# A perceiver layer on one core: late tables, 66-row score operands, weights prepared in another order, key copies ahead of loads, and 20 spare products at the start

## The chip, the cores and the metric

The kernel runs on one core of a Trainium2 chip. The metric is the device time of one execution, in microseconds. A core has five engines with queues of their own: TensorE (PE in the profile, its weight loads PEld), VectorE (DVE), ScalarE (ACT), GpSimd (POOL) and SyncE (SP). Here SP and, at the start, ACT issue the DMA transfers.

## The reference, cut to what matters

```
x = x + xattn(ctx, layernorm(x), mask)   # 256 latents attend to 4096 context rows and to themselves
x = x + attn(layernorm(x))               # delta rule: triangular solve, then scores; then an MLP
x = x + ffn(layernorm(x))                # 8 experts, top 1, capacity
# xattn
xn = layernorm(x_ctx) ; ln = layernorm(latents)
q  = ln @ Wq.T
kv = concat([xn @ Wkv.T, ln @ Wlkv.T])   # 4096 + 256 keys and values, 4 heads of 64
qn = rmsnorm(q) * SCALE ; kn = rmsnorm(k)
out = softmax(mask(qn @ kn.T)) @ v ; return out @ Wo.T + bo
```

The context is 4096 x 192, the latents are 256 x 256. Everything is float32 at the inputs and the output.

## The kernel before, in words

The program has three stages. **Keys and values**: the context is taken in 16 groups of 256 rows (g = 0 to 15), and the latents themselves make a 17th. **Attention**: 34 steps of two groups and heads each make scores, exponentials and weighted values. **The rest**: the delta rule, the MLP and the experts.

*Before the first group.* The layer norm of the context is folded into the weights: `wc` is Wkv times the norm's gain (L821, from `colc`, a small table of gains and offsets cut in three blocks of channels and held in two lanes of 64 partitions), less the mean over the channels (L830, which needs a product from PE, `cmean_mm`). `bfree` (L824) and a product with it give `bw`, what the offsets add. On DVE the latents' own norm (`norm`, L786 to L803) stands between `bfree` and L830; its power of -0.5 comes from POOL (L454). After L830 DVE takes the statistics of context group 0 and turns the mask into float16 (L940), and only then the first keys out of PSUM (L881).

*One group.* SP loads its rows (`ctxn`, for the statistics) and its transposed rows in two lanes (`ctxt`, for the product). PE multiplies (`keys_values`, L1292, 24 records). DVE scales the keys (L881), ACT scales the values (L578), squares (L609), makes high parts (L602, L587), and POOL scales to unit length (L484) and makes low parts (L479, L490). PE transposes the key pairs two groups later (L1374), ACT stores them into `keyB` (L618). The upper 64 partitions of a key need a copy at partitions 0 to 63: SP sends that copy as a DMA (`copy_high`, L368, R<-R) into `keyA`. Four groups later PE multiplies head 0 of `keyA` with the queries (`first_scores`, L1382), and DVE takes the maxima (L912).

*SP's order.* SP executes its queue in order, waits included. `reload(g, s)` waits for the statistics of group g, issues `ctxn` of group g+2 (L359), waits for the product of group g, and issues the two `ctxt` transfers of g+2 (L353). `copy_high(g)` waits for `keyB` of group g and for the landing of the copy before (L366, L367), then issues L368. In the loop the order is `reload(g)`, then `copy_high(g-3)`. At the start SP issues two loads of Wkv (L372), eight of the small table (L376 to L379) and the context groups 0 and 1, while ACT issues x, two parts of `rowv` (rows of gains and biases, broadcast to 128 partitions), two parts of `cst` (identity, triangle, counts), the mask and three small tables.

*Zero rows.* The key operand `keyA` and the query operands `qT_max`, `qT_exp` have 66 used rows: 64 channels, a row of ones for the shift, a row for the mask. The products take all 128 partitions, and POOL clears the rest with three memsets (L461 to L463), the last over 128 x 8704 values of R.

*Queries.* `latent_queries` on PE gives q in PSUM (bank 4). ACT squares it and copies it, DVE makes the factor (L836 to L839), POOL multiplies twice (L470, L472), DVE splits it into float16 parts (`q_split`, L844 to L848), PE transposes (`turn_q`), DVE stores (`q_store`, L853, L854).

*Spare products.* `keep_clock(n, bank)` issues n products of 128 x 256 float16 whose result nobody reads.

Of the kernel before, what the change touches and what calls it, by code (L numbers as in the profile page):

```python
# [84 lines left out]
def perceiver_layer(nc, x, ctx, ctxT, mask, wkvT, wqT, wlkvT, woT, gates, lrw, outw, w1, w2, gateT, wi, wo,  # L85
                    rows, cols, cols_ctx, consts, levels, key_ones, out):
    with ExitStack() as stack:
# [254 lines left out]
        lane = (slice(0, CK), slice(CK, P))  # L342

        @block.sync
        def _(sp):
# [34 lines left out]
            load_ctx(0, 0)  # L380
            load_ctx(1, 1)
            sp.dma_start(wq, v(wqT, "(k p) n -> p k n", k=2)).then_inc(sem("latent_weights_in"), 16)
            sp.dma_start(wl, v(wlkvT, "(k p) n -> p k n", k=2)).then_inc(sem("latent_weights_in"), 16)
            for g in range(4):
                reload(g, g % 2)
                if g == 0:

                    sp.wait_ge(sem("rows_clear"), 1)
# [4 lines left out]
                if g == 3:  # L393
                    copy_high(0)
# [7 lines left out]
            sp.dma_start(keyA[0:DH, :, NCTX:], keyB[0:DH, :, NCTX:]).then_inc(sem("latent_high"), 16)  # L402

# [35 lines left out]
        def _(pool):  # L439
# [11 lines left out]
            def power(job):  # L451
# [47 lines left out]
            for g in range(7):  # L499
                pool_step(g, g % 2)  # L500
# [21 lines left out]

            for k in range(DUOS):
                prob_low(k)


            power(R_DN)
            power(R_DN1)
# [238 lines left out]
        def _(dve):  # L767
# [174 lines left out]
            for g in range(7):  # L942
# [5 lines left out]
                if g == 4:  # L948
                    q_store()
# [845 lines left out]
```

## Time and profile before

| | |
|---|---|
| runs shown | 298.45, 298.9, 301.5 us; median 298.9 |
| profiled execution | 299.93 us, span 298.1 us |
| PE, DVE, ACT, POOL busy | 247.0, 178.3, 159.2, 140.6 us |
| granted TensorE clock | mean 0.977; 0.5 from about 35.3 to 42.1, 223.0 to 226.4 and 236.7 to 240.1 us, else recorded as 1.00 |
| share of the chain that ended last | PE 43%, DVE 19%, ACT 12%, DMA 10% |
| stages (us from the span's start) | 0 to 26 start, to 96 keys and values, to 108 latents' own, to 180 attention, to 298 the rest |

The span is what the profiler saw of the engines; some 1.8 us of the execution lie around it. Busy shares are means over stages with different limits, so each stage is read by itself.

### The profile page before, as it was taken

What the parts mean: (1) busy time and instruction counts of PE and PEld (TensorE: products, weight loads), DVE (VectorE), ACT (ScalarE), POOL (GpSimd) and SP (SyncE); (2) the same over time, 40 slices, a digit from 0 to 9 for tenths busy, and PEclk for the clock granted to TensorE, in tenths of its full rate; (3) what the DMA queues carried; (4) which work ended last, traced back from release to release, by engine and by line L of the source; (5) the groups of instructions that cost most, each with busy time, mean ns of one, the idle gap of its engine ahead of it and who ended that gap; (6) DMA issues with size and microseconds to landing.
All of it is one profiled execution on the core that took longest, in us unless ns stands there. A gap on an engine that the chain in (4) does not pass through costs nothing.

```text
span 298.1 us, 6331 instructions
## 1 busy us (share of the span) xinstructions
PE 247.0 (83%) x2274; PEld 187.0 (63%) x2274; DVE 178.3 (60%) x487; ACT 159.2 (53%) x312; POOL 140.6 (47%) x138
## 2 busy tenths in 40 slices
PE   0099199889988889999999988899679699999985
PEld 0077077656666658899897767678457454554652
DVE  0289596977666888889895326487463728322102
ACT  1014559898888869999999990211000313332311
POOL 2085858787778458778788880380020500000000
PEclk9999869999999999999999999999998889999999
DMA  7962616666653149327090626990000002276501
GB/s 221 288 162 63 161 31 169 176 164 168 163 155 80 37 152 393 148 65 239 7 291 6 220 83 215 395 395 1 0 3 0 0 0 55 88 271 222 184 31 35
DMA packets 35122, 41.26 MB, mean 138 GB/s; under 512 B 2965, under 2 KB 31381, under 8 KB 34965
## 3 DMA queue, kind: packets, MB, share of 16 engines
q1 hardware_dynamic: 33640, 38.49, 42.2%
q10 hardware_dynamic: 1456, 2.44, 2.5%
q8 instruction: 16, 0.26, 0.4%
q14 instruction: 10, 0.07, 0.1%
HBM read 38.53 MB, written 0.26 MB: 130 GB/s over the span
## 4 chain that ended last, share of the span: by engine, by line
PE 43%; DVE 19%; ACT 12%; DMA 10%; issue 6%; SPq 4%; POOL 4%; DVEq 0%; POOLq 0%; ACTq 0%
DMA R<-R 8%; PE banks L1285 7%; PE banks L1706 6%; ACT S L677 6%; PE banks L1292 6%; PE banks L1667 5%; PE banks L1382 3%; ACT banks L685 3%; PE banks L1483 2%; DMA small<-in_cols_ctx_dram 2%; PE banks L1457 2%; SPq L353 2%; PE banks L1458 2%; DVE S L940 2%; PE banks L1299 2%
## 5 line engine op out<-in xcount | busy, mean ns | idle before, releaser
L520 POOL TENSOR_TENSOR S<-S 128x768 f16<-128x768 f32 (+1 forms) x34 | 54.9, 1615 | 14.2 <-ACT S L681 14.2
L1292 PE MATMUL banks<-S 64*128 64x256 f32 x384 | 47.5, 397 | 1.1 <-issue 1.0
L912 DVE TENSOR_REDUCE S<-banks 128x2 f32<-128x512 f32 (+1 forms) x68 | 45.9, 684 | 2.4 <-PE banks L1382 1.1
L1292 PEld LDWEIGHTS banks<-S 64*128 64x128 f32 x384 | 37.9, 195 | 8.1 <-issue 4.0
L677 ACT ACTIVATE S<-banks 128x1024 f16<-128x1024 f32 x34 | 35.4, 1040 | 3.0 <-PE banks L1458 2.9
L1457 PE MATMUL banks<-S,R 128*128 128x256 f16 x136 | 31.5, 272 | 2.5 <-DVE S L1013 1.6
L1458 PE MATMUL banks<-S,R 128*128 128x256 f16 x136 | 31.5, 272 | 0.0
L1285 PE MATMUL banks<-S 128*128 128x256 f32 (+3 forms) x112 | 27.1, 390 | 4.4 <-DVE S L1058 1.8
L1382 PE MATMUL banks<-R,S 128*128 128x256 f16 (+1 forms) x134 | 25.4, 273 | 5.0 <-DMA R<-R 4.2
L454 POOL TENSOR_TENSOR rstd<-var_eps,mhalf 128x2 f32<-128x2 f32 x7 | 5.5, 794 | 50.9 <-DVE var_eps L794 50.9
L1483 PE MATMUL banks<-R,S 128*128 128x129 f16 x272 | 28.2, 220 | 1.4 <-POOL S L520 1.0
L479 POOL TENSOR_TENSOR S<-S 128x256 f16<-128x256 f32 x32 | 20.8, 671 | 14.4 <-ACT S L602 14.0
L681 ACT ACTIVATE S<-banks 128x768 f32<-128x768 f32 (+1 forms) x34 | 27.6, 810 | 0.0
L1486 PE MATMUL banks<-R,S 128*128 128x65 f16 x272 | 27.3, 192 | 0.0
L1483 PEld LDWEIGHTS banks<-R,S 128*128 128x128 f16 x272 | 24.2, 97 | 2.9 <-POOL S L520 1.2
L1285 PEld LDWEIGHTS banks<-S 128*128 128x128 f32 (+1 forms) x112 | 19.6, 186 | 9.7 <-ACT S L569 4.4
L1013 DVE TENSOR_TENSOR S<-banks,S 128x256 f16<-128x256 f32 (+1 forms) x34 | 14.9, 439 | 17.2 <-ACT banks L685 12.6
L1486 PEld LDWEIGHTS banks<-R,S 128*128 128x128 f16 x272 | 24.0, 98 | 0.3
L569 ACT ACTIVATE S<-banks 128x256 f32<-128x256 f32 (+2 forms) x7 | 2.8, 399 | 37.7 <-PE banks L1273 25.9
L490 POOL TENSOR_TENSOR R<-S,R 128x512 f16<-128x512 f32 (+1 forms) x17 | 19.2, 1127 | 3.8 <-DVE R L971 2.7
L881 DVE SCALAR_TENSOR_TENSOR S<-banks,small,S 128x256 f32<-128x256 f32 x32 | 14.0, 479 | 8.5 <-PE banks L1292 8.3
L1706 PE MATMUL banks<-R,S 128*64 128x256 f32 x160 | 18.4, 382 | 0.0
(216 smaller groups left out, 474.5 us busy)
## 6 DMA issues: line engine op xcount, KB each, us to landing
R<-in_wo_dram SPq DMA_DIRECT2D x11, 1024.0 KB, 5.7
S<-in_ctxT_dram SPq DMA_DIRECT2D x32, 192.0 KB, 3.5
R<-in_wi_dram SPq DMA_DIRECT2D x6, 1024.0 KB, 11.8
wi_res<-in_wi_dram SPq DMA_DIRECT2D x5, 1024.0 KB, 8.8
S<-in_ctx_dram SPq DMA_DIRECT2D x16, 192.0 KB, 2.5
R<-R SPq DMA_DIRECT2D x16, 128.0 KB, 2.7
rowv<-in_rows_dram ACTq DMA_DIRECT2D x1, 1280.5 KB, 7.4
S<-in_gates_dram SPq DMA_DIRECT2D x1, 768.0 KB, 4.4
```

The costliest lines, as they stand in the source:

```text
L520: pool.tensor_tensor(p_lo[:, k % PV_RING, 0:n], prob[:, k % PROB_RING, 0:n], p_hi[:, k % PV_RING, 0:n], ALU.subtract).then_inc(sem("plo0_d ...
L677: act.activation(p_hi[:, k % PV_RING], both, ACT.Exp, scale=1.0 / (RANGE * RANGE)).then_inc(sem("exp_high"), 1)
L681: act.activation(prob[:, k % PROB_RING, 0:n], both[:, 0:n], ACT.Exp, scale=1.0 / (RANGE * RANGE)).then_inc(sem("exp_done"), 1)
L912: dve.tensor_reduce(pmax[:, :, bass.ds(i, 1)], v(bank[banks + s], "p (a k) -> p a k", a=2), AX.X, ALU.max).then_inc(sem("max_done"), 1)
L1285: ins = pe.matmul(dst, lhsT[k], rhs[k], start=k == 0, stop=k == n - 1)
L1292: ins = pe.matmul(dst[l], stationary[half, k], moving[half, k], start=k == 0, stop=k == NCK - 1)
L1382: ins = pe.matmul(bank[banks + s][:, a * T:(a + 1) * T], qT_max[:, h, a * P:(a + 1) * P], keyA[:, h, bass.ds(i * PAIR, PAIR)], start=True, ...
L1457: pe.matmul(into[:, t * T:(t + 1) * T], keyA[:, h, at], qT_exp[:, h], start=True, stop=False)
L1458: ins = pe.matmul(into[:, t * T:(t + 1) * T], keyB[:, h, at], qT_hh[:, h], start=False, stop=True)
L1483: pe.matmul(bank[4 + h % 2][:, a * VD:a * VD + VL + DH], p_hi[:, s, at], values[:, 0:VL + DH], start=i == 0 and t == 0 and a == 0, stop=la ...
L1486: ins = pe.matmul(bank[4 + h % 2][:, a * VD:a * VD + VL], p_lo[:, s, at], values[:, 0:VL], start=False, stop=last, skip_group_check=True)
L1706: ins = pe.matmul(bank[p % 2][at:at + W, 0:C], hT[:, p % 2, i, at:at + W], wo_of(e)[:, i], start=i == 0, stop=i == IT - 1)
```

## The change

1. **Tables.** The later part of `rowv`, the later part of `cst` and three small tables are no longer issued by ACT at the start, but by SP behind the last key copy. POOL's product of the gains waits for the first part of `rowv` alone; adding `bo` to x moves from before the attention steps into their middle.
2. **Small table.** Its eight transfers on SP become four, and two of 128 partitions are issued by ACT ahead of everything. SP issues `wq` between context groups 0 and 1, and `wl` three groups later.
3. **66 rows.** The score products take rows 0 to 65 of `keyA`, `qT_max`, `qT_exp`; the three memsets and the wait `rows_clear` go.
4. **Order of the preparation.** DVE takes the latents' statistics before the weights are there, and L830's subtraction comes ahead of the latents' last scaling. PE issues 20 spare products first. The transposes of the latents stand in the middle of group 0's product. ACT makes `bw` ahead of the first deviation.
5. **Queries.** DVE multiplies q by its factor straight from PSUM; POOL multiplies once, inside group 1's step. `q_store` comes one group earlier.
6. **Key copies.** `copy_high(g-3)` comes ahead of `reload(g)`.
7. **The end.** POOL waits for the second norm's rows before it adds x1 and xm, and for `sel_done` before it adds x2 and xn. `keep_clock` is 28 for 22, 18 for 10, and a new one of 5.

```
             for half in lane:
                 at = half.start
-                sp.dma_start(colc[half, 0], cols_ctx[0:CK, 0:3]).then_inc(sem("wc_in"), 16)
                 sp.dma_start(colc[at:at + 32, 1], cols_ctx[CK:, 0:3]).then_inc(sem("wc_in"), 16)
                 sp.dma_start(colc[at + 32:at + CK, 1], cols_ctx[0:32, 1:4]).then_inc(sem("wc_in"), 16)
-                sp.dma_start(colc[half, 2], cols_ctx[32:, 1:4]).then_inc(sem("wc_in"), 16)
...
             with sp.Fori(2, NCP // 2 - 1) as it:
                 for s in range(2):
+                    copy_high(2 * it + s - 3)
                     reload(2 * it + s, s)
-                    copy_high(2 * it + s - 3)
...
+            sp.dma_start(rowv[:, early:], rows[early:].partition_broadcast(P)).then_inc(sem("tables_in"), 16)
+            sp.dma_start(cst[:, C_TRI:], consts[:, C_TRI:]).then_inc(sem("tables_in"), 16)
...
-            pool.memset(qT_max, 0.0)
-            pool.memset(qT_exp, 0.0)
-            pool.memset(per_head_room[:, :, 0:NKEY // 2], 0.0).then_inc(sem("rows_clear"), 1)
-
             pool.wait_ge(sem("lat_done"), H2)
-            pool.wait_ge(sem("tables_in"), 80)
+            pool.wait_ge(sem("rows0_in"), 16)
...
-            pool.wait_ge(sem("qr_ready"), 1)
-            pool.tensor_tensor(heads8(qn), heads8(qf), per_head(qr), ALU.mult).then_inc(sem("pool_link"), 1)
-            pool.wait_ge(sem("pool_link"), 2)
-            pool.tensor_tensor(heads8(qn), heads8(qn), gqk.unsqueeze(1).to_broadcast([P, 2 * HEADS, DH]), ALU.mult
-                               ).then_inc(sem("qn_ready"), 1)
+            def query_gain():
+                pool.wait_ge(sem("pool_link"), 1)
+                pool.wait_ge(sem("q_scaled"), 1)
+                pool.tensor_tensor(heads8(qn), heads8(qf), gqk.unsqueeze(1).to_broadcast([P, 2 * HEADS, DH]), ALU.mult
+                                   ).then_inc(sem("qn_ready"), 1)
...
+                if k == DUOS // 2:
+                    pool.wait_ge(sem("tables_in"), 80)
+                    pool.tensor_tensor(xbuf[:], xbuf[:], row2("bo"), ALU.add).then_inc(sem("bias_added"), 1)
...
+            pool.wait_ge(sem("nrm_done"), 2 * H2)
             pool.tensor_tensor(x1, x1, xm, ALU.add).then_inc(sem("res_ready"), 1)
...
             pool.wait_ge(sem("xn_ready"), 2)
+            pool.wait_ge(sem("sel_done"), 2)
             pool.tensor_tensor(x2xn, x2[:], xn, ALU.add).then_inc(sem("x2xn_ready"), 1)
...
+            act.dma_start(colc[:, 0], cols_ctx[0:CK, 0:3].unsqueeze(0).to_broadcast([2, CK, 3])
+                          ).then_inc(sem("wc_in"), 16)
+            act.dma_start(colc[:, 2], cols_ctx[32:, 1:4].unsqueeze(0).to_broadcast([2, CK, 3])
+                          ).then_inc(sem("wc_in"), 16)
...
+                dve.tensor_tensor(heads8(qf), heads8(bank[4]), per_head(qr), ALU.mult).then_inc(sem("q_scaled"), 1)
...
-                if g == 4:
+                if g == 3:
                     q_store()
...
+            pe.wait_ge(sem("pool_consts"), 1)
+            for _ in range(20):
+                pe.matmul(bank[0][:, 0:2 * P], ones16[:], ones[:].bitcast(F16), start=True, stop=True)
...
-                    ins = pe.matmul(bank[banks + s][:, a * T:(a + 1) * T], qT_max[:, h, a * P:(a + 1) * P],
-                                    keyA[:, h, bass.ds(i * PAIR, PAIR)], start=True, stop=True)
+                    ins = pe.matmul(bank[banks + s][:, a * T:(a + 1) * T], qT_max[0:KR, h, a * P:(a + 1) * P],
+                                    keyA[0:KR, h, bass.ds(i * PAIR, PAIR)], start=True, stop=True)
...
-            keep_clock(22, bank[2])
+            keep_clock(28, bank[2])
             turn((bank[0], bank[1]), tok, "tok_done", 0, "nT_mm")
+            keep_clock(5, bank[3])
             moved("nT*_done", 3)
             by_token(bank[2], tokT, gt_sb[:], "logit_mm")
-            keep_clock(10, bank[3])
+            keep_clock(18, bank[3])
```

**DVE before the first keys.** `small` holds `colc`, `wi_res` the raw weights, the latents and `bfree`, `S` the prepared weights and the mask. Before:

```order
L821 TENSOR_SCALAR S<-wi_res,small 128x256 [waits wc_in,pool_consts,dve_link]
...
L824 TENSOR_SCALAR wi_res<-ones,small 128x128 [waits wg_done]
...
L786 BN_STATS stats<-xbuf 128x6 [waits rows0_in,x_in,bfree_done]
...
L794 TENSOR_SCALAR var_eps<-mv 128x2 [waits dve_link]
L798 SCALAR_TENSOR_TENSOR wi_res<-xbuf,mv,rowv 128x256 x2
L803 SCALAR_TENSOR_TENSOR wi_res<-wi_res,rstd,rowv 128x256 [waits rstd_ready,dve_link]
...
L830 TENSOR_TENSOR S<-S,banks 128x768 [waits cmean_mm]
L860 BN_STATS small<-S 128x6 [waits ctx_in0,wprep_done]
```

After:

```order
L826 BN_STATS stats<-xbuf 128x6 [waits x_in,pool_consts,dve_link]
...
L831 TENSOR_SCALAR var_eps<-mv 128x2 [waits dve_link]
L835 TENSOR_SCALAR S<-wi_res,small 128x256 [waits wc_in,var_ready]
...
L838 TENSOR_SCALAR wi_res<-ones,small 128x128 [waits wg_done]
...
L842 SCALAR_TENSOR_TENSOR wi_res<-xbuf,mv,rowv 128x256 [waits rows0_in]
...
L846 TENSOR_TENSOR S<-S,banks 128x768 [waits cmean_mm,dve_link]
L850 SCALAR_TENSOR_TENSOR wi_res<-wi_res,rstd,rowv 128x256 [waits rstd_ready,wprep_done]
```

The statistics of the latents now stand ahead of the wait for `wc_in`, and their last scaling behind the subtraction.

**SP in the loop over the groups.** `S<-in_ctx_dram` and `S<-in_ctxT_dram` are the loads, R<-R is the key copy; ISA and REGISTER_ALU rows are waits and counters. Before:

```order
L359 DMA S<-in_ctx_dram 128x2x192
L353 ISA
L353 DMA S<-in_ctxT_dram 64x3x256 x2
L366 ISA
L368 ISA
L368 REGISTER_ALU
L368 DMA R<-R 64x4x256
```

After:

```order
L369 DMA R<-R 64x4x256
L359 REGISTER_ALU
L360 ISA
L360 DMA S<-in_ctx_dram 128x2x192
L354 ISA
L354 DMA S<-in_ctxT_dram 64x3x256 x2
```

The copy, with its two waits, now stands ahead of both loads of a step.

## Rows read from the trace of the kernel before

**Rows 1.** The chain of waits in order of time: start us, us, what

```profile
6.29 6.84 DMA small<-in_cols_ctx_dram
...
18.07 0.87 DVE S L830
...
26.27 0.89 DVE S L881 x2
...
39.96 0.89 DVE S L881 x2
```

**Rows 2.** DMA issues, 0 to 14 us: times issued, KB each, median us to landing

```profile
rowv<-in_rows_dram ACTq DMA_DIRECT2D x1, 1280.5 KB, 7.4
...
xbuf<-in_x_dram ACTq DMA_DIRECT2D x1, 256.0 KB, 3.0
```

**Rows 3.** Timeline, 18 to 48 us: start us, us, engine, line, operation, idle before

```profile
18.81 7.35 POOL L463 MEMSET R<- 128x8704 f32 x1
...
20.31 5.93 DVE L940 TENSOR_SCALAR S<-S 32x128 f16<-32x128 uint8 x1
...
47.90 0.88 DVE L881 SCALAR_TENSOR_TENSOR S<-banks,small,S 128x256 f32<-128x256 f32 x2 [0.97 <-PE banks L1292]
```

**Rows 4.** PE groups, 14 to 17, 25 to 30, 37.8 to 42.8: busy us, mean ns

```profile
L1285 PE MATMUL banks<-S,wi_res 128*128 128x256 f32 x6 | 2.9, 660 | 14.2 <-DVE S L821 14.2
...
L1292 PE MATMUL banks<-S 64*128 64x256 f32 x46 | 5.2, 381 | 0.0
...
L1292 PE MATMUL banks<-S 64*128 64x256 f32 x24 | 4.9, 590 | 0.0
```

**Rows 5.** PE's waits, 20 to 96 us: us in total, times, longest

```profile
PE banks L1382 <- DMA R<-R: 3.1, 5, 0.7
```

**Rows 6.** Timeline, 86 to 96 us, two groups of the loop

```profile
86.97 0.84 ACT L578 ACTIVATE S<-banks,small 128x256 f32<-128x256 f32 x2 [1.13 <-PE banks L1292]
87.04 1.30 SPq L353 DMA_DIRECT2D S<-in_ctxT_dram  x2
...
90.82 0.82 ACT L578 ACTIVATE S<-banks,small 128x256 f32<-128x256 f32 x2
...
91.94 0.39 PE L1382 MATMUL banks<-R,S 128*128 x2 [0.60 <-DMA R<-R]
...
95.23 0.88 DVE L881 SCALAR_TENSOR_TENSOR S<-banks,small,S 128x256 f32<-128x256 f32 x2 [1.17 <-PE banks L1292]
```

**Rows 7.** DMA issues, 60 to 90 us

```profile
S<-in_ctxT_dram SPq DMA_DIRECT2D x14, 192.0 KB, 3.5
```

**Rows 8.** Groups, 104 to 180 us: busy us, mean ns, idle before

```profile
L520 POOL TENSOR_TENSOR S<-S 128x768 f16<-128x768 f32 x33 | 54.2, 1644 | 14.2 <-ACT S L681 14.2
...
L1382 PEld LDWEIGHTS banks<-R,S 128*128 128x128 f16 x106 | 8.3, 97 | 2.9 <-DMA R<-R 1.3 <-DVE S L912 1.0
...
L1401 PEld LDWEIGHTS banks<-R,S 64*128 64x128 f16 x2 | 0.1, 94 | 0.6 <-ACT R L618 0.6
```

**Rows 9.** Timeline, 220 to 241 us

```profile
220.45 1.26 POOL L542 TENSOR_TENSOR S<-S 128x512 f32<-128x512 f32 x1
220.58 1.80 DVE L803 SCALAR_TENSOR_TENSOR S<-S,rstd,rowv 128x256 f32<-128x256 f32 x2 [0.27 <-POOL rstd L454]
...
223.49 3.42 PE L1285 MATMUL banks<-S 128*128 128x256 f32 x8 [0.61 <-DVE S L1058]
...
227.58 1.96 PE L1285 MATMUL banks<-S 128*128 128x256 f32 x8 [0.67 <-DVE S L1141]
...
232.07 0.88 DVE L803 SCALAR_TENSOR_TENSOR S<-S,rstd,rowv 128x256 f32<-128x256 f32 x2 [0.27 <-POOL rstd L454]
...
235.57 1.26 POOL L548 TENSOR_TENSOR S<-xbuf,S 128x512 f32<-128x512 f32 x1
...
235.75 1.12 DVE L1164 SCALAR_TENSOR_TENSOR rt<-rt,cst 128x16 f32<-128x16 f32 x1
...
237.49 3.16 PE L1299 MATMUL banks<-ones,id 128*128 128x256 f16 x16
```

More of the change, by code:

```diff
@@ L342, in perceiver_layer @@
         lane = (slice(0, CK), slice(CK, P))
+        early = ROW["bo"][0]
         @block.sync
@@ L499, in _ @@
             for g in range(7):
-                pool_step(g, g % 2)
+                if g == 1:
+                    value_low(0, 0)
+                    low(0, 0)
+                    query_gain()
+                    scale_keys(1, 1)
+                else:
+                    pool_step(g, g % 2)
             with pool.Fori(0, 4) as it:
@@ L650, in _ @@
                     act.activation(qsq, bank[4], ACT.Square).then_inc(sem("q_sq"), 1)
-                    act.activation(qf, bank[4], ACT.Copy)
                     act.wait_ge(sem("q_ss"), 1)
@@ L818, in _ @@
             dve.wait_ge(sem("pool_consts"), 1)
-            dve.wait_ge(sem("wc_in"), 160)
+            dve.wait_ge(sem("x_in"), 16)
+            for a in range(2):
+                ins = dve.bn_stats(stats[:, a], xbuf[:, a])
+            link(ins)
+            for a in range(2):
+                ins = dve.bn_aggr(mv[:, a], stats[:, a])
+            link(ins)
+            link(dve.tensor_scalar(var_eps[:, 2 * R_LAT:2 * R_LAT + 2], mv[:, :, 1], 1.0 + LN_EPS, LN_EPS * LN_EPS,
+                                   ALU.mult, ALU.add), "var_ready")
+            dve.wait_ge(sem("wc_in"), 128)
             for k in range(NCK):
@@ L824, in _ @@
                 ins = dve.tensor_scalar(bfree[:, k], ones[:], colc[:, k, 2:3], None, ALU.mult)
-            link(ins, "bfree_done")
-            dve.wait_ge(sem("x_in"), 16)
+            ins.then_inc(sem("bfree_done"), 1)
             dve.wait_ge(sem("rows0_in"), 16)
-            norm(xbuf, lat, R_LAT, "ln_l_g", "ln_l_b", "lat_done", twice=True)
+            for a in range(2):
+                ins = dve.scalar_tensor_tensor(lat[:, a], xbuf[:, a], mv[:, a, 0:1], row("ln_l_g"),
+                                               ALU.subtract, ALU.mult)
+            link(ins)
             dve.wait_ge(sem("cmean_mm"), 1)
@@ L831, in _ @@
                  "wprep_done")
+            dve.wait_ge(sem("rstd_ready"), R_LAT + 1)
+            for a in range(2):
+                dve.scalar_tensor_tensor(lat[:, a], lat[:, a], rstd[:, 2 * R_LAT + a:2 * R_LAT + a + 1],
+                                         row("ln_l_b"), ALU.mult, ALU.add).then_inc(sem("lat_done"), 1)
             def q_norms():
@@ L947, in _ @@
                     q_split()
-                if g == 4:
+                if g == 3:
                     q_store()
@@ L1326, in latent_queries @@
                 turn(bank[5], lat, "lat_done", 0, "lnT_mm")
+            def latent_queries():
                 pe.wait_ge(sem("lnT_done"), 1)
-                pe.wait_ge(sem("latent_weights_in"), 32)
+                pe.wait_ge(sem("latent_weights_in"), 16)
                 by_token(bank[4], lnT, wq, "q_raw_mm")
@@ L1340, in turn_q, with keys_values @@
                 ins.then_inc(sem("qT_mm"), 1)
-            def keys_values(g, s):
+            def keys_values(g, s, between=None):
                 if not (isinstance(g, int) and g < 2):
@@ L1350, in keys_values @@
                                    ctxt[:, s, :, t * P:(t + 1) * P], wc)
+                    if t == 0 and between is not None:
+                        between()
                 ins.then_inc(sem("kv_mm"), 1)
@@ L1371, in turn_keys @@
                     pe.wait_ge(sem("keyB_done"), 16 * (g - 1))
+                if isinstance(g, int) and g == 0:
+                    pe.wait_ge(sem("q_scaled"), 1)
                 for h in range(HEADS):
@@ L1419, in _ @@
             for g in range(7):
-                pe_step(g, g % 2)
                 if g == 0:
+                    keys_values(0, 0, latents_turned)
                     latent_queries()
+                else:
+                    pe_step(g, g % 2)
                 if g == 3:
@@ L1456, in scores @@
                         at = slice(i * PAIR + t * P, i * PAIR + (t + 1) * P)
-                        pe.matmul(into[:, t * T:(t + 1) * T], keyA[:, h, at], qT_exp[:, h], start=True, stop=False)
+                        pe.matmul(into[:, t * T:(t + 1) * T], keyA[0:KR, h, at], qT_exp[0:KR, h], start=True, stop=False)
                         ins = pe.matmul(into[:, t * T:(t + 1) * T], keyB[:, h, at], qT_hh[:, h],
```

32 lines of the change are left out of this document (13 added, 19 removed).

## The prediction, written before the changed kernel was run

> **What bounds the kernel now.** I read first the chain of waits in order of time, because the stages have different limits. Its start is DMA: the last transfer of the small table is issued at 6.29 and lands 6.84 later, at 13.13 [rows 1]. Nothing else of size runs on DVE or PE before. Then the chain goes through DVE, and the striking piece is the mask's conversion L940: 5.93 us for 32 x 128 elements, after which the first keys leave PSUM at 26.27 [rows 1, 3]. From there I follow one kind of event, DVE's first L881 of a group: group 0 at 26.27, group 2 at 39.96 [rows 1], group 4 at 47.90 [rows 3], group 15 at 95.23 [rows 6]. So the last eleven groups take (95.23 - 47.90) / 11 = 4.30 us each, while the first four take 5.4.
>
> The timeline of two groups [rows 6] shows why 4.30: ACT goes from 86.97 to 90.82, 3.85, without a pause, but in every second group it waited 1.13 for PE's product, and PE had waited 0.60 for the key copy. PE's waits hold 3.1 us of this [rows 5]. In the attention stage ACT's exponentials set the pace and POOL is idle 14.2 us over 33 steps, 0.43 a step [rows 8]. The last stage is a chain of small dependent steps, with a few lengthened ones [rows 9].
>
> **The small table (parts 1 and 2).** Four of SP's eight issues go, at about half a microsecond each: the first stood at 2.20 and the last at 6.29 [rows 1], some 0.58 apart, so the last of four starts at about 3.95. What is left is the landing. The 6.84 was among 1280.5 KB of late rows, which themselves took 7.4 [rows 2]; x, alone ahead in its queue, took 3.0 [rows 2]. Those bound it: 3.95 + 3.0 = 6.95 and 3.95 + 6.84 = 10.8. The large tables no longer compete, so I take the near end plus a quarter of a microsecond, 7.2: **-5.9**. A page has a lower price: the Trainium skill, "DMA: Bandwidth & Descriptors", Anatomy of one DMA, gives a fixed cost of about 2.0 us for a transfer that GpSimd issues. By that the table would be there at 5.95 and the sum would be 1.25 us lower; no row shows so short a landing while others load.
>
> **From the table to the first keys (parts 3 and 4).** Before, this takes 26.27 - 13.13 = 13.1. Call the table's landing T. After, on DVE: three scalings 0.9 (to T+0.9), three `bfree` 0.7 (to T+1.6), the latents' first scaling 0.9 (to T+2.5), the subtraction at 0.87 [rows 1] (to T+3.45), with the product `cmean` beside it if TensorE is at 2.4 GHz. On PE: `cmean` to T+2.4, `bfree`'s product to T+3.8, half of group 0's product (1.43) to T+5.3, the latents' transposes 0.66 to T+5.95, the other half to T+7.4. (Durations without a group here are those of the same instructions in the timeline before; 24 records took 2.86 at the higher clock.) DVE meanwhile scales the latents (T+4.4), takes group 0's statistics and converts the mask (T+6.1). First keys at T+7.45 = 14.65, where 26.27 stood: **-11.6** in all, of which 5.9 is counted.
>
> Two choices are in this. First, L940. It ended at 26.24, the memset of R at 26.16 (18.81 + 7.35) [rows 3]: I read its 5.93 as waiting for the memset and take 0.2 without it; the other end is that it is slow by itself. If it were, keys would start at about T+11.8, 4.3 later. The Trainium skill's "GPSIMD Engine Reference", Specifications, says that GpSimd shares its SBUF interfaces with VectorE, with contention for Vector instructions in a 2-port mode or with two SBUF inputs; by that rule the wait goes with the memset, and the sum stands. Second, the clock. The first products took 660 ns a record where later ones of like size took 381, and 590 where the granted clock was 0.5 (the 1.2 GHz level) [rows 4]; the profile records 1.00 there, and I believe the durations. The 20 spare products run from about 2.1 on, so PE has worked before T, and I take the higher level. The other end is no help: `cmean` would end 1.3 later and group 0's product 2.07 longer (4.93 for 2.86).
>
> **Queries (part 5).** Group 0's step on DVE grows by the product from PSUM, 0.7. POOL's one multiplication now stands behind the low part of group 0, which needs ACT's high part in group 1's step. I get group 1's keys at T+13.15, POOL's multiplication from T+16.7 to T+17.95 (1.26, as for L542's equal shape [rows 9]), `q_split` to T+21.5 (3.5, taken unchanged), group 2's keys at 28.7 for 39.96: -11.3, so **+0.3** is given back. From group 2 to 4 the order is the old one (low part, transposes, product): 7.94 again. PE is idle about 4.9 before group 4's product; if the clock falls there, 2.07 comes on top. I take it as not falling and keep it for the range. `q_store` (1.4) delays group 4 by 0.4 instead of group 5 by 1.3: **-0.5** after taking what PE would have waited anyway.
>
> **Key copies (part 6).** Bounds: gain nothing, or bring each step to ACT's 3.85 [rows 6], 11 x 0.45 = 5.0. But SP is one queue. The copy waits for ACT's store of group g-3, which ends 3.95 after ACT's step g-1 began, about when product g ends. Behind it stand 0.67 (the copy's issue), 0.45 (`ctxn`) and the two `ctxt` issues of 0.65; the second lands 3.5 after it starts [rows 7]. So the rows of group g+2 are there 0.1 + 0.67 + 0.45 + 0.65 + 3.5 = 5.4 after product g, and must be there two periods less 2.86 after it. That asks for a period of 4.1, or 4.2 with the copy's 128 KB ahead of them in the queue. I take 4.18: 11 x 0.12 = **-1.3**. What was PE's wait for the copy becomes PE's wait for `ctxt`.
>
> **66 rows.** A weight load of 128 rows takes 97 ns and one of 64 rows 94 [rows 8]. At most 3 ns a load, and ACT sets the pace there: nothing. The memsets' removal is counted above.
>
> **The bias in the middle of attention.** 1.26 on POOL, as the equal shape of L542 takes [rows 9]; POOL has 0.43 a step to spare and its result is used two steps later, so three steps absorb it. Zero; at most +1.3. The tables' 1.7 MB land behind the last copy and are needed 40 us later.
>
> **The end (part 7).** L803 took 1.80 beside POOL's L542 and 0.88 without [rows 9]: -0.9. L1164 took 1.12 beside L548 [rows 9]; its neighbours take 0.2: -0.9, of which the 18 spare products eat about 0.6 (18 x 0.108 end at 236.9). The product L1285 took 3.42 for the usual 1.96, 1.46 lost, and 16 spare ones took 3.16, where 22 take 2.56, which held the selection back 0.9 [rows 9]. With less idling before, I take half of the 1.46 and most of the 0.9: together -1.5. Sum **-2.7**, bounds -0.9 and -3.9.
>
> **Sum.** -5.9 - 5.7 + 0.3 - 0.5 - 1.3 - 2.7 = -15.8. The profiled execution had 299.93; that gives 284.1. The median of the runs is 1.0 lower (298.9), so the forecast for runs is **283.1 us**.
>
> **The rivals.**
> 1. *As forecast*: 0.55.
> 2. *Loads starve.* `ctxt` lands later than 3.5 because copy and loads now come in one burst. At a landing of 4.8 the period is about 4.6, worse than before: 11 x 0.42 = +4.6, **287.7**. For it: transfers took 6.8 and 7.4 in the crowded start [rows 1, 2]. Against: 3.5 was the median with the copy behind. 0.17.
> 3. *The loop reaches ACT's pace* and the clock holds at the end: 3.7 more in the loop, 1 more in the end: **278.4**. For it: ACT's 3.85 without pause [rows 6]. 0.16.
> 4. *L940 is slow by itself*: +4.3, **287.4**. Against: the two ends 0.08 apart. 0.05.
> 5. *The table lands no sooner after its issue* (6.8): +3.6, **286.7**. 0.04.
> 6. *Slower than before: TensorE stays at 1.2 GHz through the groups.* PE's work then is 4.93 a product instead of 2.86. 2.07 x 16 = 33 us, **316**. It decides from nine groups on (19 / 2.07). Against: from 42 to 223 us the granted clock was 1.00 with the same mix, and shorter steps leave less idling. 0.03, a third of it within 1%.
>
> About 1% (3 us) is what a measurement of this kernel tells from no change. Faster by more: 0.97; within: 0.01; slower: 0.02. The range leaves out the far half of case 3 and case 6: from 278.0 (case 3 with a little from T) to 288.5 (case 2 or 4 with 1 us of the clock).
>
> **What would show it.** The first TENSOR_SCALAR with `small` at 7 to 7.5; the mask's conversion at 0.2; L881's successor at 14 to 15.5, group 2's at 28 to 29.5, group 4's at 36 to 37.5; steps of 4.1 to 4.25, with PE waiting for `ctxt`, not for R<-R; the attention stage unchanged near 2.0 a step; the last stage 2 to 3 shorter. I'm wrong if the steps are longer than 4.3, if the early stage gives under 9 us, or if the clock drops between groups 2 and 4.

## The result, and the profile after

The changed kernel takes **290.75 us** (median; 289.93 to 291.74) against 298.68 (298.45 to 301.5) of the kernel before on the same chip: a ratio of 0.9715, 95% interval 0.9648 to 0.9782. The forecast was 283.1 with a range of 278.0 to 288.5, so the gain came, but at half its size, and the time lies above the range. The profiled execution took 291.12, its span is 289.3 us for 298.1.

Moments of one event each split the difference of the two spans. "First keys" is DVE's first L881, after L901; the first exponential is L677, after L682; "spare x12" is the start of the 12 spare products behind the attention steps; "selection" the start of the product of 128x512 float16 x8.

| stretch | before | after | difference | in my sum |
|---|---|---|---|---|
| start to the small table landed | 13.13 | 8.40 | -4.73 | -5.9 |
| to first keys of group 0 | 13.14 | 9.33 | -3.81 | -5.7 |
| to group 2 | 13.69 | 13.43 | -0.26 | +0.3 |
| to group 4 | 7.94 | 9.44 | +1.50 | -0.5 |
| to group 15 | 47.33 | 49.65 | +2.32 | -1.3 |
| to the first exponential | 14.45 | 14.51 | +0.06 | 0 |
| to spare x12 | 70.16 | 70.82 | +0.66 | 0 |
| to selection | 60.65 | 57.01 | -3.64 | -2.7 |
| to the end | 57.61 | 56.71 | -0.90 | 0 |

The chain of waits in order of time (start us, us, what), where [rows 1] showed 6.29 and 6.84, 26.27 and 39.96:

```profile
3.94 4.46 DMA small<-in_cols_ctx_dram
...
9.43 1.84 PE banks L1305 x6
11.27 4.15 PE banks L1312 x24
...
17.73 0.89 DVE S L901 x2
...
31.16 0.89 DVE S L901 x2
...
40.60 0.89 DVE S L901 x2
...
43.56 0.92 ACT R L624
44.62 0.67 SPq L369
45.51 0.44 SPq L360
46.14 0.61 SPq L354
46.86 3.73 DMA S<-in_ctxT_dram
50.63 4.57 PE banks L1312 x24
```

The table was issued at 3.94, as worked out (3.95), but landed 4.46 later, not 3.25. The last six rows are new and show one step of the loop: ACT stores keys (L624), SP may now issue the copy (L369), then the loads behind it in its queue (L360, L354), and PE starts when they have landed.

The timeline at the start (start us, us, engine, line, operation, idle before):

```profile
2.13 4.45 PE L1339 MATMUL banks<-ones 128*128 128x256 f16 x20 [2.13 <-POOL R L453]
...
9.43 1.84 PE L1305 MATMUL banks<-S,wi_res 128*128 128x256 f32 x6 [2.85 <-DVE S L835]
...
11.20 2.93 PE L1312 MATMUL banks<-wi_res 64*128 64x256 f32 x12
...
15.13 0.19 DVE L960 TENSOR_SCALAR S<-S 32x128 f16<-32x128 uint8 x1
...
34.74 1.04 PE L1402 MATMUL banks<-id,S 128*128 128x128 f16 x8 [4.59 <-POOL S L479]
35.57 1.91 PE L1362 MATMUL banks<-id,wi_res 128*66 128x128 f16 x16
```

The mask's conversion is 0.19 for 5.93 [rows 3]. The spare products are over at 6.58, PE stands idle 2.85, and `bfree`'s product takes 2.93 where the same 12 records take 1.57 in other runs below. Later PE waits 4.59 for POOL's low part, and the transposes of the queries take 1.91 instead of the 1.06 that a run below has. The table by stretches (us, PE, PEld, DVE, ACT, POOL busy and count, PEclk, DMA share, GB/s) says that these are stretches at the lower clock level (0.50, 1.2 GHz; the two 0.57 are means that take in some time at the higher level):

```profile
12.00:14.00 2.00, 2.00 (x12) 1.56 (x12) 1.93 (x7) 0.00 (x0) 0.32 (x1) 0.50 0.66 132
...
34.00:38.00 4.00, 3.25 (x28) 3.03 (x30) 3.04 (x13) 4.00 (x12) 3.82 (x6) 0.57 0.35 82
51.00:55.00 4.00, 4.00 (x24) 2.97 (x20) 0.57 (x4) 1.04 (x3) 2.81 (x4) 0.57 0.75 187
```

PE's waits, 20 to 92 us (us in total, times, longest), and SP's from 0 to 92. [rows 5] was a wait for the copy, 3.1 in all and 0.7 at most; that wait is gone, and a larger one for the transposed rows is there:

```profile
PE banks L1312 <- DMA S<-in_ctxT_dram: 7.4, 5, 3.1
PE banks L1402 <- POOL S L479: 6.6, 6, 4.6
...
SPq L369 <- ACT R L624: 17.9, 10, 5.4
```

Two of those waits in the timeline of PE:

```profile
50.63 4.55 PE L1312 MATMUL banks<-S 64*128 64x256 f32 x24 [1.82 <-DMA S<-in_ctxT_dram]
...
67.03 2.86 PE L1312 MATMUL banks<-S 64*128 64x256 f32 x24 [3.14 <-DMA S<-in_ctxT_dram]
```

At the end, against [rows 9]: L803 (now L808) never is 1.80, L1164 (now L1184) is 0.18 for 1.12, no product takes 3.42, and the 16 spare ones take 1.91 for 3.16.

```profile
216.32 0.88 DVE L808 SCALAR_TENSOR_TENSOR S<-S,rstd,rowv 128x256 f32<-128x256 f32 x2 [0.27 <-POOL rstd L458]
...
218.31 1.97 PE L1305 MATMUL banks<-S 128*128 128x256 f32 x8 [0.61 <-DVE S L1078]
...
229.12 0.18 DVE L1184 SCALAR_TENSOR_TENSOR rt<-rt,cst 128x16 f32<-128x16 f32 x1
...
230.42 1.91 PE L1319 MATMUL banks<-ones,id 128*128 128x256 f16 x16
```

### The profile page after: what moved, and what is told of

It reads as the page before. It is cut to its first block, busy times and chain, and to the rows that moved or that the text cites. A ratio compares the mean times of both kernels' runs of the same rounds, so it can differ in the third digit from the quotient of the medians.

```text
span 289.3 us, 6406 instructions
## 1 busy us (share of the span) xinstructions
PE 250.6 (87%) x2313; PEld 190.0 (66%) x2313; DVE 171.3 (59%) x488; ACT 158.7 (55%) x311; POOL 130.4 (45%) x134
## 4 chain that ended last, share of the span: by engine, by line
PE 50%; DVE 16%; ACT 13%; issue 7%; DMA 6%; SPq 3%; POOL 3%; DVEq 0%; ACTq 0%; POOLq 0%
PE banks L1305 8%; PE banks L1312 7%; PE banks L1737 6%; PE banks L1698 5%; ACT S L682 4%; DMA S<-in_ctxT_dram 4%; PE banks L1513 3%; PE banks L1410 3%; PE banks L1487 3%; PE banks L1488 3%; PE banks L1319 3%; ACT R L624 2%; ACT banks L690 2%; DVE S L932 2%; PE banks L1516 2%
## 5 line engine op out<-in xcount | busy, mean ns | idle before, releaser
L682 ACT ACTIVATE S<-banks 128x1024 f16<-128x1024 f32 x34 | 35.3, 1038 | 3.7 <-PE banks L1488 3.2
L1487 PE MATMUL banks<-S,R 66*128 66x256 f16 x136 | 32.0, 272 | 2.4 <-DVE S L1033 1.5
L1488 PE MATMUL banks<-S,R 128*128 128x256 f16 x136 | 32.1, 273 | 0.0
L1305 PE MATMUL banks<-S 128*128 128x256 f32 (+3 forms) x112 | 25.6, 374 | 4.0 <-DVE S L1078 1.8
L1410 PE MATMUL banks<-R,S 66*128 66x256 f16 (+1 forms) x134 | 25.3, 272 | 1.2 <-DMA R<-R 1.1
L1305 PEld LDWEIGHTS banks<-S 128*128 128x128 f32 (+1 forms) x112 | 18.4, 176 | 9.2 <-ACT S L575 3.5
L901 DVE SCALAR_TENSOR_TENSOR S<-banks,small,S 128x256 f32<-128x256 f32 x32 | 14.0, 480 | 14.6 <-PE banks L1312 14.5
L484 POOL TENSOR_TENSOR S<-S,small 128x512 f32<-128x512 f32 x16 | 16.7, 1044 | 8.1 <-DVE small L927 8.1
```

Source lines behind the costliest of these rows:

```text
L682: act.activation(p_hi[:, k % PV_RING], both, ACT.Exp, scale=1.0 / (RANGE * RANGE)).then_inc(sem("exp_high"), 1)
L1305: ins = pe.matmul(dst, lhsT[k], rhs[k], start=k == 0, stop=k == n - 1)
L1410: ins = pe.matmul(bank[banks + s][:, a * T:(a + 1) * T], qT_max[0:KR, h, a * P:(a + 1) * P], keyA[0:KR, h, bass.ds(i * PAIR, PAIR)], start ...
L1487: pe.matmul(into[:, t * T:(t + 1) * T], keyA[0:KR, h, at], qT_exp[0:KR, h], start=True, stop=False)
L1488: ins = pe.matmul(into[:, t * T:(t + 1) * T], keyB[:, h, at], qT_hh[:, h], start=False, stop=True)
```

## The experiments

Two questions came out of the table: what lengthened the loop (+2.32 for -1.3), and how much of the rest is the clock. All times are medians; the kernels ran on more than one chip, and each ratio is against runs of the kernel before on the same chip, so totals of different rows are best compared by their ratios. The columns on groups come from one profiled execution of each kernel. "Lag 5" means that head-0 scores stand five groups behind instead of four; "bias behind" and "all best" are experiments 10 and 11.

| kernel | us | ratio, 95% | group 0, 2, 4, 15 | 4 to 15 |
|---|---|---|---|---|
| after | 290.75 | 0.9648-0.9782 | 17.73, 31.16, 40.60, 90.25 | 49.65 |
| before, copies first | 299.35 | 0.9957-1.0042 | 26.34, 40.02, 47.96, 95.30 | 47.34 |
| before, 66 rows | 295.55 | 0.9833-0.9918 | 22.25, 36.65, 44.59, 91.54 | 46.95 |
| loads first | 288.61 | 0.9577-0.9716 | 17.06, 30.49, 39.79, 86.30 | 46.51 |
| 40 spare | 287.94 | 0.9562-0.9716 | 15.88, 29.30, 39.55, 86.34 | 46.79 |
| no spare | 290.76 | 0.9623-0.9772 | 17.06, 30.48, 41.04, 92.03 | 50.99 |
| old end | 293.32 | 0.9791-0.9892 | 17.36, 30.79, 41.27, 88.63 | 47.36 |
| loads first, lag 5 | 284.08 | 0.9478-0.9546 | 16.95, 30.38, 40.84, 82.95 | 42.11 |
| loads first, 40 spare | 287.77 | 0.9549-0.9659 | 15.74, 29.17, 39.62, 85.84 | 46.22 |
| copies first, lag 5 | 289.06 | 0.9610-0.9748 | 18.48, 31.90, 41.46, 87.54 | 46.08 |
| bias behind | 284.08 | 0.9456-0.9550 | 18.45, 31.89, 41.19, 82.96 | 41.77 |
| all best | 282.72 | 0.9406-0.9497 | 16.33, 29.75, 40.48, 83.70 | 43.22 |
| gap filled | 280.73 | 0.9380-0.9470 | 15.81, 29.23, 37.50, 79.37 | 41.87 |

**1. SP's order, undone in the changed kernel.**

```
-                    copy_high(2 * it + s - 3)
                     reload(2 * it + s, s)
+                    copy_high(2 * it + s - 3)
...                                       # likewise at g = 3
```

> The changed kernel with only SP's order in the groups put back: reload(g) ahead of copy_high(g-3), at g = 3 and in the loop. Theory A (the loads stand behind the copy's wait for ACT's store in SP's queue, and PE waits 7.4 us for them): PE's wait for the transposed rows falls below 1 us, its wait for the key copies comes back at about 3 us, groups 4 to 15 take 47.3 us as before instead of 49.7, total about 288.4 (2.3 less than 290.75). Theory B (the order costs nothing by itself; the loop is slower because the clock fell once and because copy and loads share one burst): at most the 1.7 us of the clock is won, PE still waits several us for the rows, total 289 to 291.

Measured 288.61, near the 288.4 of theory A. PE now waits for copies again (30 to 90 us) and no longer for the rows, in seven short waits instead of four long ones (6.7 in all), and no stretch of the loop is at the lower clock:

```profile
PE banks L1410 <- DMA R<-R: 4.4, 7, 1.1
```

**2. The same order put into the kernel before.**

> The kernel before with only the key copies moved ahead of the loads. Theory A: slower by 2 to 3 us (301 to 302) for PE's wait for the transposed rows, 5 to 8 us in place of 3.1 for the copies. Theory B: no difference within 1 us, or a gain up to 1.3 as predicted.

Measured 299.35, ratio 1.00: the loop takes 47.34 for 47.33, so theory B held here. The wait for the copy is replaced by one for the rows, of the same effect:

```profile
PE banks L1292 <- DMA S<-in_ctxT_dram: 6.8, 9, 1.2
```

So the order alone costs nothing there, and gains nothing. The interval of the totals (0.9957 to 1.0042, some 1.3 us each way) rules out theory A's loss of 2 to 3 us. My -1.3 lies at its edge; in the loop itself, where it should stand, nothing came. What differs in the changed kernel is that one wait reaches 3.1 and a stretch at the lower clock falls inside the loop.

**3. and 4. The number of spare products at the start: 40 and 0 for 20.**

```
-            for _ in range(20):
+            for _ in range(40):     # and range(0)
```

> The changed kernel with 40 spare products at the start instead of 20, so that PE works from 2.1 us until about the arrival of the small table at 8.4 to 9.4. If the clock that fell between 10.8 and 14.2 us is a matter of the idle 2.8 us ahead of it, the products with bfree take 1.4 instead of 2.9 us and the first keys come 1 to 1.5 us sooner (16.3 to 16.8 for 17.73); total 289.3 to 290. If the clock's fall has nothing to do with it, the first keys stay at 17.7 or come later by what the 40 products overrun.

> The changed kernel without the 20 spare products at the start. If they earn their place: the weights' products (1.84 and 2.93 us) run all at the lower clock, 2.9 and 2.9, and group 0's product at 2.5 to 3 instead of 1.5 a half: first keys 2 to 4 us later, total 292 to 294. If they only move the clock's fall: within 1 us of 290.75.

With 40 the first two products are short, and the first keys come at 15.88, 1.85 sooner:

```profile
9.07 1.56 PE L1305 MATMUL banks<-S,wi_res 128*128 128x256 f32 x6
...
10.56 1.57 PE L1312 MATMUL banks<-wi_res 64*128 64x256 f32 x12
```

With none they take 2.90 and 1.81, in sum as much as the 1.84 and 2.93 with 20, and the first keys come at 17.06. Part of these differences is the table's landing, which no product touches: DVE's first scaling started at 8.50 with 20, 8.14 with 40 and 7.80 with none. From there to the first keys it is 9.23, 7.74 and 9.26, so 40 products gain 1.5 and 20 gain nothing.

The loop's code is the same in the three, and yet it takes 46.79 with 40, 49.65 with 20 and 50.99 with none. "Old end" (experiment 5) has the changed kernel's 20 products and its loop, too. Stretches between group 4 and group 15 of 40, 20, none and of old end, in the columns of the table by stretches:

```profile
39.55:86.34 46.79, 39.89 (x376) 31.06 (x374) 34.90 (x121) 41.12 (x99) 36.18 (x43) 1.00 0.60 152
```

```profile
40.60:90.25 49.65, 41.51 (x376) 31.91 (x374) 34.90 (x121) 40.55 (x99) 35.56 (x43) 0.97 0.61 147
```

```profile
41.04:92.03 50.99, 43.13 (x376) 33.27 (x374) 34.94 (x122) 40.57 (x100) 35.66 (x43) 0.93 0.55 139
```

```profile
41.27:88.63 47.36, 39.97 (x376) 31.37 (x374) 34.89 (x121) 40.88 (x99) 35.92 (x43) 1.00 0.60 150
```

The granted clock is 1.00, 0.97 and 0.93: none, one and two stretches of 3.4 us. PE's busy time rises by 1.6 and 3.2 us. The longest wait for the transposed rows was 1.7, 3.1 and 3.1, and 1.9 in old end. So the long loop of the changed kernel goes with the clock falling inside it. The number of spare products does not decide that: with the same 20 and the same loop, one execution took 49.65 at 0.97 and the other 47.36 at 1.00. Without a fall this loop takes 46.8 to 47.4, and of the 3.1 by which experiment 1 shortened it only 0.3 to 0.9 is left for the order. What made the clock fall in some executions stays open. Whether a slow product makes the next wait long or the wait makes the clock fall these runs do not part: a wait of 1.82 stood before the product of 4.55 above, and one of 3.10 before such a product with none, but the wait of 3.14 was followed by one of 2.86.

**5. The end as it was** (part 7 undone).

```
-            pool.wait_ge(sem("nrm_done"), 2 * H2)
...
-            pool.wait_ge(sem("sel_done"), 2)
...
-            keep_clock(28, bank[2])
+            keep_clock(22, bank[2])
...
-            keep_clock(5, bank[3])
...
-            keep_clock(18, bank[3])
+            keep_clock(10, bank[3])
```

> The changed kernel with part 7 undone: POOL's two added waits taken out, and 22, 0 and 10 spare products in place of 28, 5 and 18. The last stage, from the spare products ahead of the output's transposes to the end, took 118.1 us before and 113.6 after. Theory A (part 7 is the whole of it): it is back at 118.1, total 4.5 above 290.75, 295.3. Theory B (the two contended VectorE operations are worth 1.8 and the rest is where the clock happens to fall): 115.4 to 116.5, total 292.5 to 293.5.

From spare x12 to selection it takes 60.63, against 57.01 with part 7 and 60.65 before: part 7 is worth 3.6 in the profiled executions. (Of the seven other kernels whose last stage is the changed one's, six take 56.98 to 57.01 here; "loads first" takes 58.26, with the clock at 0.70 from 203 to 206 us and 0.60 from 206 to 208.) The profiled execution as a whole took 293.2, only 2.1 above 291.12, because in it the loop, whose code is unchanged, took 47.36 for 49.65; the medians differ by 2.6, as theory B had it, and the stage by 3.6. The run puts back POOL's waits and the spare products together, and so does not say which of them kept the clock up. The two lengthened DVE instructions and the slow products are back:

```profile
214.54 1.26 POOL L548 TENSOR_TENSOR S<-S 128x512 f32<-128x512 f32 x1
214.67 1.80 DVE L806 SCALAR_TENSOR_TENSOR S<-S,rstd,rowv 128x256 f32<-128x256 f32 x2 [0.27 <-POOL rstd L458]
...
217.57 3.43 PE L1303 MATMUL banks<-S 128*128 128x256 f32 x8 [0.61 <-DVE S L1076]
...
229.67 1.26 POOL L554 TENSOR_TENSOR S<-xbuf,S 128x512 f32<-128x512 f32 x1
229.84 1.12 DVE L1182 SCALAR_TENSOR_TENSOR rt<-rt,cst 128x16 f32<-128x16 f32 x1
```

From selection to the end it takes 56.72, as after (56.71) and as "before, copies first" (56.75). The 57.61 of before is thus no part of the change: 0.9 of that one execution.

**6. 66 rows alone, in the kernel before.**

```
-            pool.memset(per_head_room[:, :, 0:NKEY // 2], 0.0).then_inc(sem("rows_clear"), 1)
...
-                    ins = pe.matmul(bank[banks + s][:, a * T:(a + 1) * T], qT_max[:, h, a * P:(a + 1) * P],
+                    ins = pe.matmul(bank[banks + s][:, a * T:(a + 1) * T], qT_max[0:KR, h, a * P:(a + 1) * P],
```

> The kernel before with part 3 alone: 66-row operands, without the three memsets and the waits for them. Theory A (the mask's conversion L940 only waits for the memset of R): it takes 0.2 us instead of 5.93, the first keys come at about 22 instead of 26.27, group 4 about 4 us sooner, total 294.5 to 295.5. Theory B (the conversion is slow by itself): first keys at 26.2, total within 1 us of before. On the attention stage, from the first exponential to the spare products behind it, 70.3 us before and 71.0 in the changed kernel: 70.3 if the added 0.7 is POOL's bias in its middle, 71.0 if it is the 66-row operands.

Measured 295.55, a ratio of 0.983 to 0.992: theory A held at the first keys (22.25), while at group 4 it is 3.3 us for the 4 expected.

```profile
20.50 0.19 DVE L934 TENSOR_SCALAR S<-S 32x128 f16<-32x128 uint8 x1
22.25 0.88 DVE L875 SCALAR_TENSOR_TENSOR S<-banks,small,S 128x256 f32<-128x256 f32 x2 [1.56 <-PE banks L1286]
```

The conversion waited for the memset: without it, it takes 0.19 and the first keys come 4.02 sooner. The attention stage shows something else. First exponential to spare x12 is 70.57 (105.66 to 176.23), for 70.16 before (the expectations say 70.3 and 71.0 where the table above has 70.16 and 70.82). Two exponentials of its middle, in the 66-row kernel and before:

```profile
128.54 1.02 ACT L672 ACTIVATE S<-banks 128x1024 f16<-128x1024 f32 x1
...
130.56 1.02 ACT L672 ACTIVATE S<-banks 128x1024 f16<-128x1024 f32 x1
```

```profile
136.43 1.02 ACT L677 ACTIVATE S<-banks 128x1024 f16<-128x1024 f32 x1
...
138.43 1.02 ACT L677 ACTIVATE S<-banks 128x1024 f16<-128x1024 f32 x1
```

A step is 2.02 to 2.03 for 2.00 to 2.01, over some twenty steps that also make PE's scores for the maxima; steps without them take 1.90 in both. The 66-row form costs 0.4. Records of either form take 272 to 273 ns, but their starts lie further apart: in such a step the eight score products for the exponentials, from the first's start to the start of the next product, take 0.87 to 0.88 before and 0.89 to 0.90 with 66 rows, in each of 17 steps. Why is open. The eight kernels that have 66 rows and bo's addition in the middle take 70.81 to 70.82, so a difference of 0.2 or 0.4 in this stretch is no chance.

**7. Loads first, and head-0 scores five groups behind instead of four.**

```
...
-                if has(g - 4, NPAIR) and not (isinstance(g, int) and g == 4):
-                    first_scores(g - 4, s)
+                if has(g - 5, NPAIR):
+                    first_scores(g - 5, 1 - s)
...                                       # DVE's maxima likewise
```

> The changed kernel with the loads ahead of the copies and the scores of head 0 five groups behind instead of four, so that neither the loads nor the copies are waited for. Theory A (SP's queue alternates copy and load, and whichever stands behind is waited for over two steps; with one more group of slack ScalarE's 3.85 us a step is the bound): groups 4 to 15 take 43 to 44 us instead of 46.5, total 285.5 to 286.5 against 288.6 with the loads ahead alone. Theory B (the pace of 4.25 is set by something else, the engines' chain or the DMA's bandwidth): 46 to 47 us, total 288 to 289.

Measured 284.08, below even theory A's 285.5 to 286.5. The loop takes 42.11, 3.83 a group, which is ACT's pace [rows 6]. PE's waits from 30 to 90 us, all that are listed:

```profile
PE banks L1401 <- POOL S L479: 5.8, 5, 4.6
PE banks L1311 <- ACT S L584: 1.0, 4, 0.3
```

No wait for a DMA is left, while the DMA engines move more. From 40 to 80 us, this kernel, then the changed one:

```profile
40.00:80.00 40.00, 37.56 (x356) 29.16 (x352) 32.05 (x112) 37.52 (x92) 32.87 (x39) 1.00 0.70 176
```

```profile
40.00:80.00 40.00, 32.09 (x290) 24.42 (x288) 27.80 (x96) 32.12 (x79) 28.05 (x34) 0.96 0.62 149
```

At 176 GB/s nothing waits, at 149 PE waited 7.4 (20 to 92 us): bandwidth is not the limit, the order of the transfers and the place of their readers are.

**8. Loads first and 40 spare products.**

> The changed kernel with the loads ahead of the copies and 40 spare products at the start. If the two gains are of different places (the loop 3.1, the start 1.2 to 1.9), they add: groups 4 to 15 in 46.5, total 286.5 to 287. If both were one thing, that the clock does not fall within the groups, they do not add: 287.5 to 288.6 as either alone.

287.77, as with either alone (288.61, 287.94). The two do not add: the start is 1.3 sooner, and by group 15 only 0.46 of it is left.

**9. Copies first and lag 5.**

> The changed kernel with SP's order as it has it (copies ahead of loads) and head-0 scores five groups behind. Theory A: with copies first the transposed rows still are the late ones (my sum of 4.1 to 4.2 a step, 3.5 of it their landing); a later reader of the copies does not help them; groups 4 to 15 take 45.5 to 46.5, PE still waits for the transposed rows, total 287 to 288. Theory B: the copy's waits held up SP only because PE, behind a late copy, delivered late itself; with the reader five groups behind the loop runs at ACT's pace in either order: 42.1 to 42.5, total 284 to 285.

Theory A held in the loop: 46.08 from group 4 to 15, and PE waits for rows (4.9 from 30 to 90 us), not for copies; the total of 289.06 is 1 us above its 287 to 288. With the runs above this is a square. The changed kernel's loop takes 46.8 to 47.4 with copies first and lag 4 (at a steady clock), 46.2 to 46.5 with loads first and lag 4, 46.1 with copies first and lag 5, and 41.8 to 43.2 with loads first and lag 5. Each order makes one transfer late; only the later reader together with loads first covers both, in two of the four kernels that have it down to no wait at all and in the other two to 1.7 and 2.5 us.

**10. POOL's addition of bo behind the attention steps**, in the kernel of experiment 7.

> The kernel with loads first and head-0 scores five groups behind (284.08), with POOL's addition of bo to x (L530) moved from the middle of the attention steps to behind the last of them. Theory: the attention stage grew by 0.67 (70.32 before, 70.99 after) because L530 puts POOL's low parts behind it in a row of three; behind the last step POOL waits 7.54 for the next norm, so there 1.3 is free. Expected: first exponential to the 12 spare products 70.3, total 283.4. Rival: the 0.67 comes from the 66-row operands or from the large tables, and the stage stays at 70.9 to 71.0, total 284.1. Against the rival so far: the kernel with 66 rows alone had 70.73, which is neither.

First exponential to spare x12 is 70.58 (97.62 to 168.20), for 70.82 there: 0.24, so neither the theory's 0.67 nor the rival's nothing. With the 0.41 of experiment 6 the two make the 0.66 of the change. In the median (284.08 both) it can't be seen.

**11. All together**: the kernel of experiment 10, 40 spare products at the start, 12 for 18 ahead of the selection.

```
-            keep_clock(18, bank[3])
+            keep_clock(12, bank[3])
```

> Loads first, head-0 scores five groups behind, 40 spare products at the start for 20, 12 spare products for 18 ahead of the selection's product, the addition of bo behind the attention steps. Terms: base 284.08; start 1.2 (first keys at 15.8 for 16.95); addition of bo 0.67; the selection's product 0.5, since DVE had its input ready 0.58 before the 18 spare ones ended. Sum 281.7. Rival 1: the 1.2 at the start is lost again before group 4, as it was with loads first and 40 spare products (287.77 against 288.61 without), and the sum is 282.6. Rival 2: with 12 spare products the clock falls ahead of the last products (220 to 235), which costs 1 to 1.5: 283 to 284.

282.72, near rival 1. Spare x12 to selection is 56.49 for 57.01: the 0.5 came. The first keys came 0.62 sooner than in experiment 7, and that was lost ahead of group 4, where the clock fell.

**12. The idle stretch ahead of group 4 filled**, in the kernel of experiment 11.

```
+                if isinstance(g, int) and g == 3:
+                    keep_clock(32, bank[7])
```

> all_best with 32 more spare products on PE in group 3's step, between its product and the transposes of group 1, where PE waits 4.58 for POOL's low part (28.75 to 33.33 in all_best) and the granted clock then is 0.50 from about 31.7 to 38.5. Theory: the clock falls because PE stands idle there; 32 products of 0.108 fill 3.5 of the 4.58 and are over before POOL is. The transposes of the queries take 1.03 for 1.91 and group 4's product 2.86 for 4.38, so group 2 to group 4 (29.75 to 40.48, 10.73) takes 8.3 to 8.5, and the total is 280.4 to 280.7. Rival: a clock that falls whatever PE does at that time, or a loop whose loads take the gain back at once: group 15 no sooner than 1 us before 83.70 - 0.5, total 282.3 to 282.9.

280.73. The place of the rows of 34.74 and 35.57 above now reads:

```profile
28.16 3.67 PE L1317 MATMUL banks<-ones,id 128*128 128x256 f16 x32
32.80 0.62 PE L1400 MATMUL banks<-id,S 128*128 128x128 f16 x8 [0.98 <-POOL S L479]
33.26 1.06 PE L1360 MATMUL banks<-id,wi_res 128*66 128x128 f16 x16
34.25 2.86 PE L1310 MATMUL banks<-S 64*128 64x256 f32 x24
```

Group 2 to group 4 takes 8.27 for 10.73 (expected 8.3 to 8.5), and the granted clock is 1.00 over the whole span. In the totals less is sure: the two kernels ran on different chips, and the ratios are 0.938 to 0.947 here and 0.9406 to 0.9497 there. This is the fastest kernel of the study, by its ratio some 9 us below the changed one.

## Why the prediction was too low

The sum said -15.8; the two spans differ by -8.8. The forecast failed in the loop, in two choices of the clock, in a landing and in two zeros, and was too modest at the end. All three signs that it names of being wrong came: steps of 4.51 us (over 4.3), first keys only 8.5 sooner (under 9), and a clock that fell between groups 2 and 4.

**The loop, 3.6 of the 7.0.** The step was the last one of "Key copies": that a shorter period (4.18) follows from SP's new order. The mechanism it names was there, PE's wait for the copy became a wait for `ctxt`, and the median landing was 3.6 (3.5 taken). Wrong was the use of it as an even period. The waits come unevenly, five of them with 3.1 at most, and they add up to no less than those of the copies did: 7.4 for 3.1, and in the kernel before the new order gave 47.34 for 47.33. The gain of this part is nothing, not 1.3. The other 2.3 is a loop in which the clock fell, which the forecast did not price for this stretch except in rival 6; the same code without the fall takes 46.8 and 47.4. My rival 2 had the place right (4.6 a step; 4.51 came), but its means, a landing of 4.8, did not occur: the landings lie between 2.4 and 4.5.

**The clock, some 3.** I chose the higher level twice, before the first keys and before group 4, and both choices failed. Before the first keys the products took 1.84 and 2.93, and table to keys was 9.33 for my 7.45. With 40 spare products, which reach past the table's landing to 9.01, it is 15.88 less about 8.0, or 7.8: the working of that part was right to 0.4, and 1.5 was the clock. Twenty spare products that end 2.85 before the first real one bought nothing measurable (9.23 from the first scaling to the keys, against 9.26 with none). Before group 4 I wrote that the clock "not falling" is taken and 2.07 is the other end; it fell, and +1.50 came for -0.5. Not all of these 2.0 are the clock's: with the gap filled and the clock at 1.00 this stretch still takes 8.27 where I had 7.44, so about 1.2 is the clock, and 0.8 is a term of the queries that I had too low, for a reason these runs don't show.

**The landing, 1.2.** I took the near end of 6.95 to 10.8 on the ground that the large tables no longer compete. It landed at 8.40. The ground was wrong: without those tables the DMA share still is 0.97 from 4.0 to 8.4 us. The row of x (3.0) [rows 2] was a transfer alone ahead in its queue; in the changed kernel x itself took 4.2. That the loads of Wkv ahead in SP's queue made the table late is likely and not tested. The fixed cost of the Trainium skill's "DMA: Bandwidth & Descriptors", Anatomy of one DMA, about 2.0 us on the path that GpSimd issues, was further off yet: 4.46 is the measured landing on SP's queue with others loading.

**Attention, 0.7.** Two zeros in the sum were 0.41 and 0.24. "ACT sets the pace there" holds for the steps of 1.90: from 166 to 176 us of the kernel before, ACT is busy 10.00 and PE 9.16. In the steps of 2.00 PE is the slower one, so what lengthens PE shows. From 120 to 140 us of the kernel before PE is busy 19.86 and ACT 19.52:

```profile
120.00:140.00 20.00, 19.86 (x279) 18.29 (x278) 18.01 (x36) 19.52 (x29) 16.16 (x10) 1.00 0.46 152
```

I had read the duration of a weight load and not the distance of two exponentials. And the addition of bo was not absorbed by POOL's 0.43 a step: three low parts in a row ran without a pause behind it.

**The end, too modest by 0.9.** -3.64 for -2.7. The two shortened DVE instructions did what was worked out, and the clock gave back all of the 1.46, of which I had counted half, and shortened the 16 spare products by 1.25, where I had counted most of 0.9. Which part of the change kept it up was not tested.

**What held.** L940 waited for the memset: it takes 0.19 without it, and the first keys come 4.0 us sooner. The Trainium skill's "GPSIMD Engine Reference", Specifications, says that GpSimd shares its SBUF interfaces with VectorE, with contention for Vector instructions with two SBUF inputs or in a 2-port mode. The rows of L806, which reads two tensors, agree (1.80 beside POOL's addition, 0.88 without it), and L940's row would fit a 2-port mode, which no run here shows it to be in. Group 2 came 13.4 behind group 0, where I had 14.05. The forecast's side, and that rivals 4, 5 and 6 would not occur, held too.

The range was too narrow in the first place because the cases of the clock were priced one by one and each taken at its good end. Had all been taken at the bad end (+1.3, +2.07, +2.07), the same sum would have given 288.5, the upper end of the range. The other 2.2 up to 290.75 is about what the loop lost with the fall inside it.

## What to carry to other kernels

When one queue serves two kinds of transfer with waits of their own, exchanging their order moves the lateness from the one to the other. Look for the reader that can come a step later, and change both together. Spare products help only if they reach up to the work they are for; a run of them that ends some us early can be dropped or has to be longer. Where every step of a stage is said to have one bound, read the distance of two of its events at several places, as the bound may change within it.

## What was not expected of the hardware

- A conversion of 32 x 128 elements on DVE took 5.93 us while POOL's memset ran to its end, and 0.19 alone; one of 128 x 16 took 1.12 beside POOL's addition and 0.18 without.
- After idle stretches of 2.85 and 4.59 us PE's products ran at a granted clock of 0.50 for about 3.4 us; with spare products in both places the granted clock was 1.00 to the last row. Idle stretches of 1.67 and 3.14 inside the loop were not followed by a slow product, one of 1.82 and one of 3.10 were, and the same loop code ran with a fall (49.65) and without (47.36).
- Score products of 66 rows take as long a record as those of 128 (272 ns), and yet a row of eight takes 0.89 for 0.87, which makes a step 0.02 us longer where PE sets the pace. The cause is open.
